# Flags of targets made once, index tables laid by partition, and the softmax's rescaling and last-flag product on GpSimd

## The edit

Ahead of the first stage, one set of operations on 49 partitions compares all targets with their neighbours. The three flags (`pen`, `last`, `next`) go to DRAM and come back for each group, broadcast: two of them over 8 partitions in the first stage, one over 128 in the second. So `f_flags` and the comparison in `b_back` are gone. The additions that make `f_was` and `f_arg[:, 0]` and the product `f_rlast` are on GpSimd. The index tables of the start, and `put_dram` and `row_dram`, are laid so that each partition's part is contiguous. The lists of pieces of all engines are in new orders, with other lags.

```diff
-    put_dram = nc.dram_tensor("put_dram", [EG * P, T], I32, kind="Internal").ap()
-    row_dram = nc.dram_tensor("row_dram", [EG * P, 2 * T], F32, kind="Internal").ap()
+    put_dram = nc.dram_tensor("put_dram", [P, EG * T], I32, kind="Internal").ap()
+    row_dram = nc.dram_tensor("row_dram", [P, EG * 2 * T], F32, kind="Internal").ap()
...
 # SyncE
-                for i, index in enumerate((src_col, dst_col, next_col)):
-                    sp.dma_start(all_idx[:, i], index.rearrange("(g p) t -> p g t", p=P)).then_inc(idx_all, 16)
+                sp.dma_start(all_idx, idx_table.rearrange("p (i g t) -> p i g t", i=3, t=T)).then_inc(idx_all, 16)
+                sp.dma_start(all_dst, dst_table).then_inc(dst_all, 16)
...
-                    sp.dma_start(f_dst[:, k], dst_row[:, bass.ds(at_r, R + 2)].partition_broadcast(HEADS)).then_inc(f_loaded[k], 16)
...
+                def f_load_flags(a):
+                    s, at_r = a.slot(2), a.row(sp, R)
+                    if first_of(a):
+                        sp.wait_ge(flags_out, 48)
+                    held(sp, sp_passed, f_args_done, a.done(2))
+                    held(sp, sp_passed, f_rlast_done, a.done(2))
+                    sp.dma_start(f_pen[:, s], pen_dram[:, bass.ds(at_r, R)].partition_broadcast(HEADS)).then_inc(f_flagged[a.slot(U)], 16)
+                    sp.dma_start(f_last[:, s], last_dram[:, bass.ds(at_r, R)].partition_broadcast(HEADS)).then_inc(f_flagged[a.slot(U)], 16)
...
 # GpSimd
+                def f_rescales(a):
+                    s = a.slot(2)
+                    held(pool, pool_passed, f_max_done, a.done())
+                    held(pool, pool_passed, f_exps_done, a.done(1))
+                    pool.tensor_tensor(f_was[:], f_max[:, s, 0:R], f_pen[:, s], ALU.add).then_inc(f_was_done, 1)
+                    held(pool, pool_passed, f_was_done, a.done())
+                    pool.tensor_tensor(f_arg[:, 0], f_was[:], f_max[:, s, 1:R + 1], ALU.subtract).then_inc(f_args_done, 1)
+
+                def f_divisors(a):
+
+                    held(pool, pool_passed, f_rden_done, a.done())
+                    held(pool, pool_passed, f_spread_done, a.done(1))
+                    pool.tensor_tensor(f_rlast[:], f_rden[:], f_last[:, a.slot(2)], ALU.mult).then_inc(f_rlast_done, 1)
...
-                walk(pool, GROUPS, [(SPARSE, 3, f_gathers((4, 5, 6, 7))), (EACH, 0, d_products), (EACH, 2, d_base),
-                                    (SPARSE, 2, f_gathers((0, 1, 2, 3))), (EACH, 4, d_sum)], (1, 5), ROUND)
+                walk(pool, GROUPS, [(EACH, 0, d_products), (SPARSE, 7, f_rescales), (SPARSE, 8, f_divisors),
+                                    (SPARSE, 2, f_gathers((4, 5, 6, 7))), (EACH, 2, d_base),
+                                    (SPARSE, 1, f_gathers((0, 1, 2, 3))), (EACH, 5, d_sum)], (1, 4), ROUND)
...
 # VectorE
+                dve.wait_ge(dst_all, 16)
+                dve.tensor_tensor(all_same, all_dst[:, 1:R + 1], all_dst[:, 0:R], ALU.is_equal).then_inc(flags_all, 1)
+                dve.tensor_tensor(all_last, all_dst[:, 1:R + 1], all_dst[:, 2:R + 2], ALU.not_equal)
+                dve.tensor_tensor(all_next, all_dst[:, 1:R + 1], all_dst[:, 2:R + 2], ALU.is_equal).then_inc(flags_all, 1)
+                dve.wait_ge(flags_all, 1)
+                dve.tensor_scalar(all_pen, all_same, 1.0, FAR, ALU.subtract, ALU.mult).then_inc(flags_all, 1)
...
-                def f_flags(a):
...
-                    dve.tensor_tensor(f_same[:], f_dst[:, k, 1:R + 1], f_dst[:, k, 0:R], ALU.is_equal)
-                    dve.tensor_tensor(f_last[:], f_dst[:, k, 1:R + 1], f_dst[:, k, 2:R + 2], ALU.not_equal)\
-                       .then_inc(f_flags_done, 1)
...
-                    dve.tensor_scalar(f_pen[:], f_same[:], 1.0, FAR, ALU.subtract, ALU.mult).then_inc(f_pen_done, 1)
...
-                    dve.tensor_tensor(f_was[:, 0:1], f_max[:, s, 0:1], f_pen[:, 0:1], ALU.add)
                     dve.wait_ge(f_max_done, a.done())
-                    dve.tensor_tensor(f_was[:, 1:R], f_max[:, s, 1:R], f_pen[:, 1:R], ALU.add).then_inc(f_was_done, 1)
-                    after(dve, f_exps_done, a.done(1))
-                    dve.tensor_tensor(f_arg[:, 1], bank[0:HEADS, L_], f_max[:, s, 1:R + 1], ALU.subtract)
-                    dve.wait_ge(f_was_done, a.done())
-                    dve.tensor_tensor(f_arg[:, 0], f_was[:], f_max[:, s, 1:R + 1], ALU.subtract).then_inc(f_args_done, 1)
+                    dve.tensor_tensor(f_arg[:, 1], bank[0:HEADS, L_], f_max[:, s, 1:R + 1], ALU.subtract).then_inc(f_new_done, 1)
...
-                def f_divisors(a):
...
-                    dve.tensor_tensor(f_rlast[:], f_rden[:], f_last[:], ALU.mult).then_inc(f_rlast_done, 1)
...
 # ScalarE's queue
+                act.wait_ge(flags_all, 3)
+                for flag, dram in ((all_pen, pen_dram), (all_last, last_dram), (all_next, next_dram)):
+                    act.dma_start(dram.rearrange("a (g r) -> (a g) r", r=R), flag).then_inc(flags_out, 16)
+                act.dma_start(put_dram.rearrange("p (g t) -> p g t", t=T), all_put).then_inc(tables_out, 16)
+                act.dma_start(row_dram.rearrange("p (g a t) -> p g a t", a=2, t=T), all_rows).then_inc(tables_out, 16)
...
 # second stage, SyncE and VectorE
-                    sp.dma_start(b_dst[:, k], dst_row[:, bass.ds(at_r + 1, R + 1)].partition_broadcast(P)).then_inc(b_loaded[k], 16)
+                    sp.dma_start(b_next[:, k], next_dram[:, bass.ds(at_r, R)].partition_broadcast(P)).then_inc(b_loaded[k], 16)
...
-                    dve.tensor_tensor(b_next[:], b_dst[:, k, 0:R], b_dst[:, k, 1:R + 1], ALU.is_equal).then_inc(b_next_done, 1)
...
-                walk(pool, EG, [(EACH, 0, b_products), (EACH, 11, b_store(2)), (EACH, 11, b_store(3)), (SOLO, 11, b_add(2)),
-                                (SOLO, 11, b_add(3)), (EACH, 10, b_store(0)), (EACH, 10, b_store(1)), (SOLO, 10, b_add(0)),
-                                (SOLO, 10, b_add(1))], (1, 5, T), ROUND, DEEP)
+                walk(pool, EG, [(EACH, 0, b_products), (EACH, 8, b_store(2)), (EACH, 8, b_store(3)), (SOLO, 8, b_add(2)),
+                                (SOLO, 8, b_add(3)), (EACH, 7, b_store(0)), (EACH, 7, b_store(1)), (SOLO, 7, b_add(0)),
+                                (SOLO, 7, b_add(1))], (1, 5, T), ROUND, DEEP)
...
```

More of the change, by code:

```diff
@@ L293, in build @@
             "c_centred")
-        idx_all, put_all, tables_out = sems("idx_all", "put_all", "tables_out")
+        idx_all, put_all, tables_out, dst_all, flags_all, flags_out = sems(
+            "idx_all", "put_all", "tables_out", "dst_all", "flags_all", "flags_out")
         def row(v):
@@ L338, in build @@
         f_idx = fsb("f_idx", [P, U, 2, T], I32)
-        f_dst = fsb("f_dst", [HEADS, U, R + 2], I32)
+        f_pen = fsb("f_pen", [HEADS, 2, R])
+        f_last = fsb("f_last", [HEADS, 2, R])
         f_w = fsb("f_w", [1, U, R])
@@ L399, in build @@
         d_xc = fsb("d_xc", [P, U, TD * D])
+        out_at = taken[0]
         d_out = fsb("d_out", [P, U, TD, D])
@@ L406, in build, with flags_of @@
         d_loaded, d_stored = ring("d_loaded"), ring("d_stored")
+        flags_at = out_at
+        def flags_of(n, width):
+            return room[0:EG, flags_at + n * (R + 2):flags_at + n * (R + 2) + width]
+        all_dst = flags_of(0, R + 2).bitcast(I32)
+        all_pen, all_last, all_next, all_same = (flags_of(n, R) for n in (1, 2, 3, 4))
+        assert 5 * (R + 2) <= U * TD * D
         (d_xbn_done, d_v_done, d_vbn_done, d_prod_done, d_dot_done, d_arg0_done, d_arg_done, d_lnx_done, d_rstd_done, d_ex_done,
@@ L565, in step @@
                         if tiles_of_rows[0] == 0:
-                            held(pool, pool_passed, f_loaded[k], a.landed(0, 5))
+                            held(pool, pool_passed, f_loaded[k], a.landed(0, 4))
                             held(pool, pool_passed, f_xn_done, a.done(2))
@@ L673, in f_maxima @@
                     s = a.slot(2)
+                    after(dve, f_exps_done, a.done(1))
+                    after(dve, f_args_done, a.done(1))
+                    if first_of(a):
+                        dve.memset(f_max[:, s, 0:1], -FAR).then_inc(f_carry_done, 1)
+                    else:
+                        dve.wait_ge(f_max_done, a.done(1))
+                        dve.tensor_copy(f_max[:, s, 0:1], f_max[:, 1 - s, R:R + 1]).then_inc(f_carry_done, 1)
                     dve.wait_ge(f_l_done, a.done())
-                    dve.wait_ge(f_pen_done, a.done())
+                    dve.wait_ge(f_flagged[a.slot(U)], a.landed(0, 2))
                     dve.wait_ge(f_carry_done, a.done())
-                    dve.tensor_tensor_scan(f_max[:, s, 1:R + 1], f_pen[:], bank[0:HEADS, L_], f_max[:, s, 0:1], ALU.add,
+                    dve.tensor_tensor_scan(f_max[:, s, 1:R + 1], f_pen[:, s], bank[0:HEADS, L_], f_max[:, s, 0:1], ALU.add,
                                            ALU.max).then_inc(f_max_done, 1)
```

(42 more changed lines are left out.)

64 lines of the change are left out of this document (24 added, 40 removed).

## The program it belongs to

```python
edge_index = jnp.stack([src, dst])
h = jnp.maximum(_layernorm(x, axis=-1), 0.0)
x = x + _L0_gnn_ref(h, edge_attr_128, edge_weight, src, dst, ...)
h = jnp.maximum(_layernorm(x, axis=-1), 0.0)
x = x + _L1_gnn_ref(h, edge_attr_32, edge_weight, edge_index, ...)

# _L0_gnn_ref: attention over the edges of a target, gate, feed-forward
    scores = einsum('ehd,ehd->eh', k[src], q[dst]) / sqrt(d)
    logits = scores + basic_attn[:, None] @ W_dis
    mx  = segment_max(logits, dst);  e = exp(logits - mx[dst])
    att = e / (segment_sum(e, dst)[dst] + 1e-16)
    he  = segment_sum(v * att[:, :, None], dst)
    beta = sigmoid(concatenate([he, x, he - x]) @ W_beta)
    he = beta * x + (1.0 - beta) * he
    h  = layernorm(he, ln1_g, ln1_b)
    return layernorm(relu(h @ W_ff1) @ W_ff2 + he)

# _L1_gnn_ref: messages between nodes, summed by source node
    h   = x @ w_in + b_in
    Wij = (ssp(f_ij @ w_f1 + b_f1) @ w_f2 + b_f2) * rcut_ij[:, None]
    agg = segment_sum(h[idx_j] * Wij, idx_i)
    return ssp(agg @ w_o1 + b_o1) @ w_o2 + b_o2
```

## The kernel as it stood

| | before |
|---|---|
| time, median of three runs | 3270.37 us |
| the profiled execution: its time, its span | 3262.51 us, 3260.8 us |
| PE busy | 2333.3 us (72%) |
| DVE busy | 2376.6 us (73%) |
| ACT busy | 2264.1 us (69%) |
| POOL busy | 2292.5 us (70%) |
| DMA | 291.37 MB in 260212 packets, 143500 of them under 512 B |

### Profiler output for the unedited kernel

One profiled execution on the slowest core, in us unless ns is written; L12 is line 12 of the kernel. 1 busy time (PEld: TensorE's weight loads), 2 busy tenths in 40 slices (PEclk: granted clock), 3 DMA queues, 4 the chain that ended last, 5 costly groups with the idle time before them and its releaser, 6 DMA issues. The chain is left out here.

```text
span 3260.8 us, 46714 instructions
## 1 busy us (share of the span) xinstructions
PE 2333.3 (72%) x9908; PEld 1510.2 (46%) x9908; DVE 2376.6 (73%) x6591; ACT 2264.1 (69%) x5933; POOL 2292.5 (70%) x1538
## 2 busy tenths in 40 slices
PE   1788888888888888888883789989899243433432
PEld 0455554545445454454551577767677222222221
DVE  3899999999999999999996899999997111111111
ACT  1798988988889888888984998889888022222221
POOL 2677767767677676776761278878777778888886
PEclk9999988998989999899996777777777555555555
DMA  9653332333323333333323355555554222333322
GB/s 161 223 190 111 101 112 90 110 99 110 101 89 111 98 105 100 95 111 98 99 80 112 84 95 98 99 98 100 93 84 52 27 30 30 31 31 30 31 30 26
DMA packets 260212, 291.37 MB, mean 89 GB/s; under 512 B 143500, under 2 KB 170083, under 8 KB 259985
## 3 DMA queue, kind: packets, MB, share of 16 engines
q1 hardware_dynamic: 158528, 199.77, 20.5%
q0 software_dynamic: 81536, 62.77, 14.7%
q10 hardware_dynamic: 19920, 26.66, 2.7%
HBM read 154.35 MB, written 136.44 MB: 89 GB/s over the span
## 5 line engine op out<-in xcount | busy, mean ns | idle before, releaser
L478 POOL DMA_INDIRECT room<-in_x_dram,room x392 | 472.9, 1206 | 105.1 <-issue 94.8
L1034 PEld LDWEIGHTS bank<-w_c,room 128*128 128x128 f32 x3136 | 443.0, 225 | 202.2 <-issue 117.8
L1034 PE MATMUL bank<-w_c,room 128*128 128x128 f32 x3136 | 479.4, 316 | 67.4 <-ACT room L927 40.5
L593 POOL TENSOR_TENSOR room<-room 128x1024 f32<-128x1024 f32 x98 | 232.1, 2368 | 253.5 <-ACT room L945 252.5
L945 ACT ACTIVATE room<-room 128x128 f32<-128x128 f32 x784 | 328.8, 491 | 98.2 <-DVE room L812 98.1
L1206 POOL DMA_INDIRECT agg<-room x196 | 324.6, 1656 | 89.9 <-issue 63.6
L1021 PE MATMUL bank<-room,w_c 128*128 128x512 f32 x784 | 385.3, 614 | 0.0
L577 POOL TENSOR_TENSOR room<-room,wb_row 128x1024 f32<-128x1024 f32 x98 | 228.8, 2335 | 197.9 <-DVE room L730 196.9
L1206 POOL DMA_INDIRECT out_dram<-room x196 | 315.8, 1611 | 73.6 <-issue 56.4
L911 ACT ACTIVATE room<-room 128x128 f32<-128x128 f32 x784 | 319.1, 493 | 2.6 <-issue 2.6
L1594 ACT ACTIVATE room<-bank 64x512 f32<-64x512 f32 x49 | 29.0, 591 | 418.8 <-PE bank L1698 418.8
(11 more groups left out here) (210 smaller groups left out, 6347.5 us busy)
## 6 DMA issues: line engine op xcount, KB each, us to landing
room<-in_x_pairs_dram SPq DMA_DIRECT2D x98, 512.0 KB, 4.5
out_dram<-room SPq DMA_DIRECT2D x98, 512.0 KB, 3.0
agg<-zeros ACTq DMA_DIRECT2D x50, 512.0 KB
xd_dram<-room SPq DMA_DIRECT2D x49, 264.0 KB, 2.1
room<-xd_dram SPq DMA_DIRECT2D x49, 264.0 KB
room<-in_dst_row_dram SPq DMA_DIRECT2D x49, 256.5 KB
room<-in_attrT_dram SPq DMA_DIRECT2D x49, 256.0 KB
q_dram<-room SPq DMA_DIRECT2D x49, 256.0 KB, 4.8
```

The source lines that it names most:

```text
L478: pool.indirect_dma_start(to, None, dram, bass.IndirectOffsetOnAxis(ap=index, axis=0), bounds_check=last_row, oob_is_err=False).then_inc(s ...
L593: pool.tensor_tensor(d_out[:, k], d_out[:, k], d_xc[:, k].rearrange("p (j d) -> p j d", j=TD), ALU.add)\
L1034: last = pe.matmul(tiles(D_O)[:, j], d_rz[:, e * H2 + h, j * P:(j + 1) * P], w2_c[:, h], start=(h == 0), stop=(h == H2 - 1))
```

## Timing with the edit

New time over old: 0.9942, so faster.

The changed kernel takes 3248.34 us, the median of four runs (3246.06 to 3254.49), against 3268.02 us for the kernel before in the same runs: the ratio is 0.9942, with a 95% interval from 0.993 to 0.9954. It is faster by 20 us, where 160 us were forecast.

A forecast was written before the change was run, and what follows sets the result against it. The prediction took VectorE to bound the first stage. Gains of 110 us there, 20 us in the second stage and some 30 us at the start summed to 160 us, so 3110 us, with a range from 3030 to 3200.

The forecast's parts named there:

- The start: Kernel start: ScalarE idles 42 us behind issues of scattered tables; laid by partition these nearly vanish, worth some 30 us.
- The first stage: First stage: VectorE loses 3.8 us per pair of ticks, the pair falls from 34.8 to 32.5 us, 110 us.
- GpSimd's price: First stage: three operations moved to GpSimd cost 3.6 us, bringing GpSimd to some 30 us of a pair.
- The strongest way to the other side: First stage: softmax waits behind GpSimd's gathers and additions, pair grows to 36 us, whole 3280 us; chance of slower 0.05.
- The second stage: Second stage: the 0.69 us comparison leaves VectorE, ScalarE and TensorE hold back part; 0.4 us by 49 groups, 20 us.
- The sum: Whole kernel: first stage, second stage and start together save 160 us, so 3110 us; chance of faster 0.92.

## Afterwards

### Why the prediction was wrong

**The main cause.** The whole gain of the change comes from its tables: with them alone the kernel takes 3238.14 us against 3268.06, 30 us less, and the full change, 20 us less, keeps even that only in part. The largest term of the forecast, 110 us in the first stage, came to nothing, for the most part because VectorE's freed time went into waiting while GpSimd read SBUF, the on-chip memory that both work from. With the first stage's GpSimd operations on tensors replaced by fills of about the same length that read nothing, the changed kernel takes 3139 us and the kernel before 3229 us: 90 us apart instead of 20.

**The start: right.** 30 us were forecast for the tables laid by partition. Measured alone they give 30 us; ScalarE's first work moved from 55.8 to 28.1 us in the full change, since the issue of one table fell from 15.86 to 0.49 us and four issues behind it from 11.70 to 3.12.

**The first stage: the step that failed.** The prediction said that VectorE's 33.0 us of a pair of ticks fall to 29.2 us when 3.8 us of operations leave, and that a pair goes from 34.8 to about 32.5 us. The operations did leave, but a pair took 33.70 us before and 33.78 after, and VectorE stayed busy 750 of 800 us. (The 34.8 us were too long: 92 ticks were set against 1,600 us, but the last of them begins at 1723 us of a stretch that ran to 1800. At 33.70 us VectorE's part was 32.0.) The step took every busy microsecond of a row as work. Some were already waits: before the change an operation on 128x8 elements took 0.63 us at one line and 0.34 at another, 0.23 and 0.17 where nothing held it. This held time came to 1.1 us of a pair before the change and to 3.7 us after it, so 2.6 of the 3.8 us came back. Of these 3.7 us, 0.8 ended with one of the moved operations and the rest with operations that GpSimd had before too. By these ends most of the growth comes from the new orders, which put VectorE's small operations beside other GpSimd work; it was not tested by putting the first stage's orders of before back alone. The rest of the 3.8 us is smaller than it looks, too: 8x512 operations follow one another on VectorE every 0.6 us, not every 0.67 (three in a row began at 1013.64, 1014.25 and 1014.85 before the change), so what left is nearer 3.4 us. Of the 0.8 us that are then left over, 0.3 shows as idle time of VectorE (750 for 758 busy us of 800); the rest is not accounted for.

With the reads taken away a pair came to 32.95 us before the change and to 31.53 after it. So without held time the change is worth 1.4 us of a pair, some 70 us in 49 pairs, and not the 2.3 us and 110 us that were forecast. ScalarE was then the fullest engine (740 of 800 us); that it sets the 31.5 us was not shown.

What holds VectorE was read from the ends: an operation with two inputs in SBUF, started while a GpSimd tensor operation ran, ended some 0.03 us after it (221 of 308 in the changed kernel; the other 87 stand right behind a held one). The Trainium skill states this in "SBUF — State Buffer", section "Who interferes with whom": a VectorE instruction with two SBUF inputs contends with a GpSimd instruction that reads SBUF, and not with one that only writes it. The traces agree: 1.14 us at the operation held longest in the changed kernel, 0.17 with fills. That page of the Trainium skill also says, in the section "Summary: rules for kernel authors", that the one that issues second is blocked until the first has finished. The traces agree in part. GpSimd was held in its turn: before the change, its products took 2.7 us or more where VectorE's scan over 8x512 elements was running when they started (45 of 98), and at most 2.02 elsewhere. But with one piece of VectorE's list moved ahead, a VectorE operation was held for 5.26 us, through two GpSimd additions back to back (2.38 and 2.35), though it had started 0.54 us before the first of them; so the turn did not pass to it, and why is open.

**GpSimd's price: right, and beside the point.** The three moved operations take 1.26, 1.26 and 1.11 us, 3.6 us in all, as forecast. All of GpSimd's work and issues came to 27.6 us of a pair and not to some 30, mostly because its products and gathers got shorter (2.36 to 2.00 and 1.21 to 1.05 us). Moving the three was not a mistake as the lists stood: with the three back on VectorE, all else kept, the kernel took 3532 us, a pair 40.0 us with 8.9 us held. Nor was the order an easy thing to mend: with one piece of VectorE's list moved ahead, the kernel took 3470 us, a pair 38.6 us with 8.6 us held. Pair less held time is 32.6 us before, 30.1 after, 30.0 with the piece ahead and 31.1 with the three back: it spreads by 2.6 us, where the held time spreads by 7.8. That each list has its own held time is shown; which order would have the least of it was not sought.

**The strongest way to the other side** was that the softmax waits in GpSimd's queue behind gathers and additions. ScalarE's exponentials did wait for the moved subtraction, 62.7 us in 1,400, but a pair stayed at 33.8 us. The loss between the two engines came by reads from SBUF, which the prediction did not name.

**The second stage: wrong in sign.** 20 us were forecast for the comparison of 0.69 us taken from VectorE in each of 49 groups. The stage took 13 us more, 14.90 us for a group instead of 14.22. With the lists of before put back in this stage alone the whole took 3234 us, 14.5 us less, and a group 14.17 us. So the new lists, which the forecast priced at nothing, cost 10 to 16 us: 14.5 by the medians, 10 when each kernel is set against the runs of the kernel before beside it, 16 by the stage's length in the traces. The comparison was worth nothing that the runs can show: 0.05 us of a group, where a group took 14.30 us with the tables alone. The step took a share of VectorE's work for time of the stage. What sets the 14.2 us is open; TensorE, 317 of 350 us busy with the old lists back, was the fullest engine. Which place in the new lists costs the time is open too: moving TensorE's totals behind its transposes made it worse (3363 us).

**The sum.** Of the profiled spans: the tables 27 us off, the first stage 6 us on, the second 13 us on, the third as it was; 8 us less, where the medians say 20. Part of the difference is that one execution: two other kernels with the same start and first stage opened the second at 1729.2 and 1730.4 us and not at 1734.3, so 4 to 5 of the first stage's 6 us are the spread of runs.

### What to carry to other kernels

Before summing an engine's busy time, look for small operations that take several times what the same shape takes elsewhere, and compare their ends with the other engine's: on VectorE such time is not work, and it does not leave with the work. An operation with SBUF inputs that is moved to GpSimd can be paid for twice, once there and once in what it holds on VectorE (here 3.6 and 0.8 us of a pair), and every reordering of either list deals the holds anew, here from 1.1 to 8.9 us of a pair. So new orders are a change of their own and want a run of their own. A run in which GpSimd only fills its outputs, in the same places, prices the held time apart from the work.

### What the runs showed of the hardware

- A VectorE operation of 0.17 us was held for 5.26 us, through two GpSimd additions of 2.38 and 2.35 us back to back; with the three softmax operations back on VectorE, one of 0.23 us took 4.98 us in the same way. Both started while a GpSimd gather ran that had the first addition right behind it; gathers alone held no such operation.
- GpSimd is held too: its products on 128x1024 elements took 2.7 to 2.9 us where VectorE's scan over 8x512 elements from SBUF was already running, and 1.99 to 2.02 us elsewhere (45 and 53 of 98 in the kernel before).
- Fills on GpSimd hold something else: a one-input `tensor_scalar` on 128x8 elements took 0.47 us on average in the changed kernel with fills (0.20 in the kernel before with fills), and 0.16 us beside GpSimd's tensor operations.
- A table stored from SBUF in pieces of 32 bytes took ScalarE's queue 15.86 us to issue; laid contiguously by partition, 0.49 us.
- Two places of one VectorE operation in the first stage's list (with one wait added) differ by 222 us of 3,250, more than the 160 us that were forecast for the whole change.
